# Second cross-attention: inverse key norms through device memory, scores on four banks

## The chip, the cores and the metric

One Trainium2 chip, 8 cores, every core with its own 8 of the 64 batch elements and all the weights. Each core has TensorE (PE in the profile; its weight loads are PEld), VectorE (DVE), ScalarE (ACT), GpSimd (POOL) and SyncE (SP, which here only issues DMAs). The metric is the device time in microseconds of the slowest core, as the median of several runs. Nothing is exchanged between cores.

## The reference, cut to what matters

Two layers of cross-attention, self-attention and feed-forward over x (64 x 32 tokens x 256), with a context of 257 keys x 128. The changed part is the second cross-attention (`_L1_xattn_ref`), 16 heads of 128, where queries and keys are both RMS-normalised:

```python
q = rmsnorm((hidden_states @ Wq).reshape(B, Sq, H, D), gq)
k = rmsnorm((encoder_hidden_states @ Wk).reshape(B, Skv, H, D), gk)
scores = jnp.einsum('bqhd,bkhd->bhqk', q, k) * scale     # scale = 1/sqrt(D)
attn = jax.nn.softmax(scores, axis=-1)
out = jnp.einsum('bhqk,bkhd->bqhd', attn, v)
```

The kernel never forms the keys for the scores. It multiplies the queries by Wk's transpose and takes scores straight against the context. Each score must then be multiplied by the inverse norm of its key (one number per head and key: 16 x 2056 on a core) and by that of its query (one per row).

## The kernel before

The order of work on each engine is written out by hand: stages are Python functions that emit each engine's instructions, and engines meet at semaphores only. Eight PSUM banks of 128 x 512 words are shared by all.

**Key norms** (`KeyNorms`, L890 to L1048). During self-attention TensorE makes the keys in 68 pieces, ScalarE squares and VectorE sums them. `means`, `roots` and `inverse_root` (L1801) give `kn_inverse`, 128 keys x 17 x 16 heads. `bfloat_parts` (L182) splits it into three bf16 parts with five VectorE instructions. `turn` (L1030) turns the 17 pieces of 128 x 48 on TensorE, and ScalarE copies them to `rkT` (48 x 2056, bf16) in three instructions (L1048). This is the end of self-attention; the expert layer follows. ScalarE goes straight on to `take_xT(1)` (L1543) of the experts' routing, and SP waits for these copies (L1467) before it loads expert groups 2 and 3.

**Second cross-attention** (`xattn_batches` with `normed=True`, named l1x). A batch is one batch element, b = 0 to 7, of 4 head groups g (GQ = 4). A group puts 4 heads x 32 tokens on the 128 partitions and 257 keys along the free side. For each group:
- TensorE L773: a 48-deep bf16 product of `pick` (a 0/1 table) and `rkT` puts the inverse key norms of the right head on every partition, in bank 2 + g % 2. ScalarE L715 copies it to `l1x_rkr[g % 2]`.
- TensorE L776: the scores, in bank g % 2.
- VectorE L626: scores x norms to `l1x_prob`, with the row maximum. After two groups L629 makes the negative bias.
- ScalarE L724: the exponential with its row sum.
- VectorE L651 and L646: reciprocal, and the normalising multiplication.
- TensorE L824: 8 transposes of a batch. ScalarE L703: two copies to `l1x_pT`. TensorE L791 and L793: the two halves of probabilities x context. ScalarE L737: the result to `l1x_y`.

TensorE's order in step b is scores(b+1), products(b-1), in steps 5 and 6 half of the output projection of the first token tile (L804, 8 matmuls each), and transposes(b). VectorE's is the first two groups' products and maxima of b+1, a piece of other work, the last two groups', normalising of b+1, and another piece of other work. The other work quantises the weights of the next block: nine instructions in steps 0 to 4 (L2096, L2098, L2100, of 1536, 512 and 1024 columns). ScalarE's is the exponentials of b+1, the output copy of b-1, the first pT copy of b; the second comes with the next step. GpSimd splits the look-up weights beside it (L169 and L174, released by the exponentials).

The scores' two banks and the two `l1x_rkr` buffers are rings: a product into a bank waits until VectorE has read what was there two groups earlier.

## Time and profile before

| | us |
|---|---|
| runs shown | 523.18, 514.13, 542.88; median 523.18 |
| the profiled execution's own time | 510.29 |
| its span on the slowest core (core 3) | 508.5 |
| other cores | 497.2 (core 7) to 507.5 (core 4) |
| busy on core 3: PE, PEld, DVE, ACT, POOL | 415.3, 300.4, 341.7, 249.8, 146.5 |
| second cross-attention, core 3 | from 368.4 to about 443 |
| turning and taking of the key norms, core 3 | 257.57 to 260.15 |

Times within the program are microseconds from the first instruction of the span. A row of a timeline is start, duration, engine, line, what is written and read, and in brackets how long the engine stood idle and what released it. A row of the chain of waits is one link of the chain that ended last.

### The profile page before, as it was taken

How to read it: one execution, taken by the hardware profiler on the slowest of the kernel's cores; microseconds unless marked ns; L12 is line 12 of the kernel's file. 1: busy time of each engine (PE TensorE's matmuls, PEld its weight loads, DVE VectorE, ACT ScalarE, POOL GpSimd, SP SyncE). 2: the span in 40 equal slices, each digit the busy share in tenths (PEclk: the TensorE clock that was granted, in tenths of full speed). 3: DMA queues.
4: the chain of work that ended last, by engine and by line, in shares of the span. 5: the costliest groups of instructions: out<-in, count | busy, mean ns of one | idle time of the engine just before them, and what ended most of it. 6: DMA issues, size and time to landing. Idle time of an engine off the chain costs nothing.

```text
span 508.5 us, 6989 instructions; the slowest of 8 cores (497.2 to 508.5 us)
## 1 busy us (share of the span) xinstructions
PE 415.3 (82%) x2457; PEld 300.4 (59%) x2457; DVE 341.7 (67%) x749; ACT 249.8 (49%) x516; POOL 146.5 (29%) x145
## 2 busy tenths in 40 slices
PE   0699995996979989879879789987878998937676
PEld 0698442463747666566668779975534565715365
DVE  0898899698493969959755575526577854376452
ACT  0688563666274637624445445262476865121220
POOL 0454515346235046900001212016141332101000
PEclk9999798799798999989898999999997999956798
DMA  7992310000004005020039545090000000000000
GB/s 232 342 325 89 131 76 0 1 1 1 0 2 165 1 4 186 1 95 0 1 105 339 177 135 209 11 299 28 1 0 3 0 0 3 0 0 1 0 0 22
DMA packets 7026, 37.97 MB, mean 75 GB/s; under 512 B 2080, under 2 KB 2720, under 8 KB 4048
## 3 DMA queue, kind: packets, MB, share of 16 engines
q1 hardware_dynamic: 6704, 37.25, 21.4%
q8 instruction: 20, 0.33, 0.2%
q10 hardware_dynamic: 288, 0.27, 0.2%
q14 instruction: 14, 0.11, 0.1%
HBM read 36.21 MB, written 1.31 MB: 74 GB/s over the span
## 4 chain that ended last, share of the span: by engine, by line
PE 45%; DVE 34%; ACT 8%; issue 8%; DMA 4%; POOL 1%; DVEq 0%; SPq 0%; ACTq 0%; POOLq 0%
PE ps L201 6%; PE ps L804 5%; PE ps L203 5%; PE ps L202 5%; DVE lu_pair L364 5%; DVE kn_sums L1009 3%; DVE lut_weights L364 3%; PE ps L776 3%; DVE l0x_prob L646 3%; PE ps L1941 3%; PE ps L793 2%; DVE ex_h L1642 2%; DMA lu_index<-L_idx 2%; PE ps L791 2%; PE ps L1339 2%
## 5 line engine op out<-in xcount | busy, mean ns | idle before, releaser
L1001 ACT ACTIVATE kn_squares<-ps 128x512 f32<-128x512 f32 (+1 forms) x68 | 40.4, 598 | 26.6 <-PE ps L203 21.9
L1009 DVE TENSOR_REDUCE kn_sums<-kn_squares 128x4 f32<-128x512 f32 (+1 forms) x68 | 42.6, 675 | 9.6 <-ACT kn_squares L1001 9.6
L174 POOL TENSOR_TENSOR ex_rest<-ex_loaded,ex_head 128x768 fp32r<-128x768 f32 x12 | 22.3, 1859 | 46.9 <-ACT ex_head L1501 46.4
L219 POOL TENSOR_TENSOR rstd_all<-veps_all,minus_half 128x1 f32<-128x1 f32 x12 | 6.9, 574 | 95.2 <-DVE veps_all L213 95.1
L201 PE MATMUL ps<-kn_wk_head,kn_ctx_head 128*128 128x512 f32 (+1 forms) x68 | 30.2, 445 | 3.3 <-ACT kn_squares L1001 2.5
L348 POOL TENSOR_SCALAR lu_pair<-lu_low_bit,lu_difference,lu_table 128x536 f32<-128x536 int32 x18 | 21.1, 1178 | 32.3 <-DVE lu_pair L364 32.3
L780 PE MATMUL ps<-ctxT,QO 128*128 128x257 f32 x64 | 25.9, 492 | 3.8 <-ACT l0x_prob L724 3.8
L724 ACT ACTIVATE l0x_prob<-ps,l0x_nb 128x257 f32<-128x257 f32 x32 | 14.9, 472 | 26.1 <-DVE l0x_nb L639 26.1
L202 PE MATMUL ps<-kn_wk_rest,kn_ctx_head 128*128 128x512 f32 (+1 forms) x68 | 26.8, 394 | 0.0
L203 PE MATMUL ps<-kn_wk_head,kn_ctx_rest 128*128 128x512 f32 (+1 forms) x68 | 26.8, 394 | 0.0
L776 PE MATMUL ps<-ctxT,QO 128*128 128x257 f32 x64 | 23.5, 450 | 3.8 <-DVE l1x_mx L626 3.8
L1106 POOL TENSOR_TENSOR sa_rsin<-sa_qk,sin 128x256 f32<-128x256 f32 (+1 forms) x20 | 14.9, 776 | 35.1 <-ACT sa_qk L1237 35.1
L364 DVE COPY_PREDICATED lu_pair<-lu_bit,lu_pair 128x536 f32<-128x536 int32 x24 | 20.1, 839 | 5.6 <-ACT lu_pair L342 3.7
L201 PEld LDWEIGHTS ps<-kn_wk_head,kn_ctx_head 128*128 128x128 f32 (+1 forms) x68 | 12.3, 181 | 19.5 <-issue 9.8
L201 PE MATMUL ps<-ex_head,ex_xT_head 128*128 128x384 f32 x64 | 23.7, 370 | 0.0
L174 DVE TENSOR_TENSOR ex_hT_rest<-ps,ex_hT_head 128x384 fp32r<-128x384 f32 x16 | 8.9, 558 | 20.6 <-ACT ex_hT_head L1666 20.6
L203 PE MATMUL ps<-ex_head,ex_xT_rest 128*128 128x384 f32 x64 | 22.0, 343 | 0.0
L202 PE MATMUL ps<-ex_rest,ex_xT_head 128*128 128x384 f32 x64 | 22.0, 343 | 0.0
L342 ACT ACTIVATE lu_pair<-lu_low_bit,lu_table,lu_difference 128x536 f32<-128x536 int32 x24 | 19.5, 827 | 2.6 <-DVE lut_weights L364 2.6
L174 POOL TENSOR_TENSOR sa_wqkv_rest<-sa_wqkv_loaded,sa_wqkv_head 128x1024 fp32r<-128x1024 f32 x5 | 12.0, 2401 | 25.1 <-ACT sa_wqkv_head L884 25.1
L646 DVE TENSOR_SCALAR l0x_prob<-l0x_prob,l0x_rfl 128x256 f32<-128x256 f32 x32 | 18.7, 627 | 0.6
L724 ACT ACTIVATE l1x_prob<-l1x_prob,l1x_nb,rq 128x257 f32<-128x257 f32 x32 | 18.8, 590 | 0.5 <-DVE l1x_nb L629 0.5
(343 smaller groups left out, 1185.6 us busy)
## 6 DMA issues: line engine op xcount, KB each, us to landing
ex_loaded<-L_experts SPq DMA_DIRECT2D x8, 1152.0 KB, 7.3
sa_wqkv_loaded<-L_wqkvT SPq DMA_DIRECT2D x1, 2560.0 KB, 26.3
s_wo<-L_Wo SPq DMA_DIRECT2D x1, 2048.0 KB, 21.0
sa_wo<-L_woT SPq DMA_DIRECT2D x1, 2048.0 KB, 8.2
lw_wo<-L_Wo SPq DMA_DIRECT2D x1, 2048.0 KB, 18.8
l1q_wq<-L_WqT SPq DMA_DIRECT2D x1, 2048.0 KB, 7.5
s_wqT<-L_WqT SPq DMA_DIRECT2D x1, 1536.0 KB, 14.6
lu_index<-L_idx SPq DMA_DIRECT2D x1, 1340.0 KB, 23.7
```

What stands on the lines that cost most here:

```text
L174: return eng.tensor_tensor(rest.bitcast(F32R), src, head, ALU.subtract)
L201: eng.matmul(out, r[0][0], r[1][0], start=start, stop=False)
L202: eng.matmul(out, r[0][0], r[1][1], start=False, stop=False)
L203: return eng.matmul(out, r[0][1], r[1][0], start=False, stop=stop)
L364: eng.copy_predicated(self.value(c, to), self.bit_of(c, bit), self.value(c, other)).then_inc(self.chosen, 1)
L646: eng.tensor_scalar(prob[q][:, g, 0:CS - 1], prob[q][:, g, 0:CS - 1], factor[q][:, g:g + 1], None, ALU.mult).then_inc(sm["norm"], 1)
L724: eng.activation(prob[p][:, g, :], src, ACT.Exp, bias=nb[p][:, g:g + 1], scale=scale, accum_out=sums[p][:, g:g + 1]).then_inc(sm["exp"], 1)
L776: eng.matmul(ps[:, g % 2, 0:CS], q, ctxT, start=True, stop=True).then_inc(sm["scored"], 1)
L780: mm = eng.matmul(ps[:, g, 0:CS], q, ctxT, start=True, stop=not masked)
L804: mm = eng.matmul(ps[:, TL, D:2 * D], Y[t][:, h, :], Bw[:, h, :], start=(h == lo), stop=(h == hi - 1))
L1001: eng.activation(self.squares[n % self.RING][0:m, :], self.pl.ps[0:m, self.BANKS[n % 2], :], ACT.Square).then_inc(s["squared"], 1)
L1009: eng.tensor_reduce(self.sums[0:m, c, a * GQ:(a + 1) * GQ], self.squares[n % self.RING][0:m, :].rearrange("p (h d) -> p h d", h=GQ), AX.X, ...
```

## The change: what it does

The inverse norms stay in fp32. `turn` turns 17 pieces of 128 x 16 (four to a bank, two banks in turn) and ScalarE copies them in five instructions to `kn_rows` (16 x 2056). ScalarE's queue then issues four DMAs that store them in device memory. In the second cross-attention SP's queue reads them back: for every batch four DMAs, each of which puts one row of 4 x 257 numbers on 32 partitions, into one of three buffers of 128 x 4 x 257; the fourth and later batches wait until VectorE has read the buffer's last user. The replication products, `pick`, `rkT` and ScalarE's 32 copies are gone, and the four groups of a batch have a score bank each.

The diff, without imports and places where only a count's name changes:

```diff
@@ -179,20 +177,6 @@
     eng.wait_ge(sem, n + 1)
     rest_of(eng, src, head, rest).then_inc(sem, 1)
-def bfloat_parts(eng, src, parts, rests, sem, n):
-    left = [src, *rests]
-    for j in range(3):
-        if j > 0:
-            eng.wait_ge(sem, n + 2 * j - 1)
-            eng.tensor_tensor(left[j], left[j - 1], parts[j - 1], ALU.subtract).then_inc(sem, 1)
-            eng.wait_ge(sem, n + 2 * j)
-        eng.tensor_copy(parts[j], left[j]).then_inc(sem, 1)
@@ -559,12 +543,13 @@
     nc, ps, QO, Bw = pl.nc, pl.ps, pl.QO, pl.Bw
     SC = float(HD) ** -0.5
+    SLOTS = 3
     ctxn = pl.at(f"{name}_ctx", [P, B, 2, CD], F32, low)
     if masked:
         lastb = pl.at(f"{name}_last_key", [P, B, CD], F32, pl.end)
         last_bias = pl.at(f"{name}_last_bias", [P, B], F32, pl.end)
     if normed:
-        rkr = [pl.at(f"{name}_rkr{j}", [P, CS], F32, pl.end) for j in range(2)]
+        rkr = [pl.at(f"{name}_rkr{j}", [P, GQ, CS], F32, pl.end) for j in range(SLOTS)]
     prob = [pl.at(f"{name}_prob{j}", [P, GQ, CS], F32, pl.end) for j in range(2)]
@@ -574,13 +559,13 @@
     sm = {k: pl.sem(f"{name}_{k}") for k in (
         "ctx_in", "scored", "nb", "exp", "rinv", "norm", "turned", "pT_scalar", "attended", "out_read", "made",
-        "added", *(("rep", "rep_out", "scaled") if normed else ("mx",)), *(("rfl", "bias") if masked else ()))}
+        "added", *(("scaled", *(f"norms_in{j}" for j in range(SLOTS))) if normed else ("mx",)), *(("rfl", "bias") if masked else ()))}
     pl.attended, pl.projected, pl.all_scored = sm["attended"], sm["added"], sm["scored"]
     pl.exponentials = sm["exp"]
     ctxT_in, q_taken, q_taken_all, made_taken, free = (
         pl.ctxT_in, pl.q_taken, pl.q_taken_all, pl.made_taken, pl.batches_free)
     if normed:
-        pl.last_scores_read = (sm["rep_out"], B * GQ), (sm["scaled"], B * GQ)
+        pl.last_scores_read = sm["scaled"], B * GQ
     tile_of = P // S
@@ -596,7 +581,15 @@
         else:
             eng.wait_ge(pl.centred_stored, 16)
-            eng.dma_start(ctxn[:, :, :, :], pl.centred_dram).then_inc(sm["ctx_in"], 16)
+            eng.wait_ge(pl.rows_stored, 16 * GQ)
+            for b in range(B):
+                if b >= SLOTS:
+                    eng.wait_ge(sm["scaled"], (b - SLOTS + 1) * GQ)
+                for a in range(GQ):
+                    eng.dma_start(rkr[b % SLOTS][a * S:(a + 1) * S, :, :].rearrange("s g k -> s (g k)"),
+                                  pl.rows_dram[a, b:b + 1, :, :].rearrange("o g k -> o (g k)").to_broadcast([S, GQ * CS])).then_inc(sm[f"norms_in{b % SLOTS}"], 16)
+                if b == 0:
+                    eng.dma_start(ctxn[:, :, :, :], pl.centred_dram).then_inc(sm["ctx_in"], 16)
@@ -618,12 +611,13 @@
             p = b % 2
             for g in (2 * m, 2 * m + 1):
-                eng.wait_ge(sm["rep_out"], b * GQ + g + 1)
                 eng.wait_ge(sm["scored"], b * GQ + g + 1)
-                if g == 0 and b >= 2:
-                    eng.wait_ge(sm["turned"], b - 1)
-                apart(pl, eng)
-                eng.tensor_tensor_reduce(out=prob[p][:, g, :], in0=ps[:, g % 2, 0:CS], in1=rkr[g % 2][:, :], scale=1.0,
+                if g == 0:
+                    eng.wait_ge(sm[f"norms_in{b % SLOTS}"], 16 * GQ * (b // SLOTS + 1))
+                    if b >= 2:
+                        eng.wait_ge(sm["turned"], b - 1)
+                    apart(pl, eng)
+                eng.tensor_tensor_reduce(out=prob[p][:, g, :], in0=ps[:, g, 0:CS], in1=rkr[b % SLOTS][:, g, :], scale=1.0,
                                          scalar=-3.0e38, op0=ALU.mult, op1=ALU.max, accum_out=mx[p][:, g:g + 1]).then_inc(sm["scaled"], 1)
@@ -704,17 +698,8 @@
         def exps(b):
             p = b % 2
-            if not normed and b >= 2:
+            if b >= 2:
                 take_pT(b - 2, 1)
-            if normed:
-                for g in range(GQ):
-                    eng.wait_ge(sm["rep"], b * GQ + g + 1)
-                    if g >= 2 or b > 0:
-                        eng.wait_ge(sm["scaled"], b * GQ + g - 1)
-                    eng.activation(rkr[g % 2][:, :], ps[:, 2 + g % 2, 0:CS], ACT.Copy).then_inc(sm["rep_out"], 1)
-                    if g == 1 and b >= 2:
-                        take_pT(b - 2, 1)
             for g in range(GQ):
@@ -762,21 +747,11 @@
                 eng.wait_ge(ctxT_in, 16)
                 eng.wait_ge(q_taken, q_taken_all)
-                if normed:
-                    eng.wait_ge(pl.norms_taken, 3)
             ctxT = pl.ctxT[:, b * CS:(b + 1) * CS]
             for g in range(GQ):
                 q = QO[:, b, 4 * g:4 * g + 4, :]
-                if normed:
-                    if g >= 2 or b > 0:
-                        eng.wait_ge(sm["rep_out"], b * GQ + g - 1)
-                    eng.matmul(ps[:, 2 + g % 2, 0:CS], pl.pick[:, g, :], pl.rkT[:, b * CS:(b + 1) * CS], start=True, stop=True).then_inc(sm["rep"], 1)
-                    if g >= 2 or b > 0:
-                        eng.wait_ge(sm["scaled"], b * GQ + g - 1)
-                    eng.matmul(ps[:, g % 2, 0:CS], q, ctxT, start=True, stop=True).then_inc(sm["scored"], 1)
-                    continue
                 if b > 0:
-                    eng.wait_ge(sm["exp"], b * GQ - GQ + g + 1)
+                    eng.wait_ge(sm["scaled" if normed else "exp"], b * GQ - GQ + g + 1)
                 mm = eng.matmul(ps[:, g, 0:CS], q, ctxT, start=True, stop=not masked)
@@ -928,13 +903,15 @@
         self.wk_loaded, self.wk_rest = (pl.at(f"kn_wk_{k}", [P, NH * HD], F32, pl.squares_off + NH * HD * 4) for k in ("loaded", "rest"))
         self.squares = [pl.at(f"kn_squares{j}", [P, width], F32, pl.idx_off if j == 0 else pl.end) for j in range(self.RING)]
-        pl.rkT = pl.at("rkT", [3 * NH, R], BF16, pl.norms_off)
+        pl.rows = pl.at("kn_rows", [NH, R], F32, pl.norms_off)
         self.sums, self.inv, self.newton = (pl.at(f"kn_{k}", [P, NC, NH], F32, pl.end) for k in ("sums", "inverse", "newton"))
-        self.parts = pl.at("kn_parts", [P, NC, 3, NH], BF16, pl.end)
         pl.norms_end = pl.end
+        self.turns = -(-NC // GQ)
+        pl.rows_dram = pl.nc.dram_tensor("key_norm_scratch", (GQ, B, GQ, CS), F32, kind="Internal").ap()
         assert pl.end <= CTX_OFF
         self.s = {k: pl.sem(f"kn_{k}") for k in (
-            "wk_loaded", "wk_head", "wk_rest", "ctx_head", "ctx_rest", "keys", "squared", "summed", "root", "newton", "parts",
+            "wk_loaded", "wk_head", "wk_rest", "ctx_head", "ctx_rest", "keys", "squared", "summed", "root", "newton",
             "turned", "taken")}
@@ -1019,33 +996,34 @@
         eng.activation(self.inv[:, :, :], self.sums[:, :, :], ACT.Sqrt).then_inc(s["root"], 1)
-    def split(self, eng):
+    def inverses(self, eng):
         s = self.s
         inverse_root(self.pl, eng, self.sums[:, :, :], self.inv[:, :, :], self.newton[:, :, :], s["newton"], 0, s["root"])
-        rests = [self.sums[:, :, :], self.inv[:, :, :]]
-        bfloat_parts(eng, self.inv[:, :, :], [self.parts[:, :, j, :] for j in range(3)], rests, s["parts"], 0)
     def turn(self, eng):
         s, ps = self.s, self.pl.ps
-        eng.wait_ge(s["parts"], 5)
+        eng.wait_ge(s["newton"], 5)
         eng.wait_ge(s["squared"], self.UNITS)
         for c in range(self.NC):
-            m = self.rows(c)
-            k = c // 8
-            if c == 16:
-                eng.wait_ge(s["taken"], 1)
-            mm = eng.transpose(ps[0:3 * NH, self.BANKS[k % 2], c % 8 * P // 2:(c % 8 * P + m) // 2].bitcast(BF16),
-                               self.parts[0:m, c, :, :].rearrange("p a h -> p (a h)"), self.pl.identb[0:m, 0:m])
-            if c % 8 == 7 or c == self.NC - 1:
+            m, k, a = self.rows(c), c // 4, c % 4 * P
+            if k >= 2 and a == 0:
+                eng.wait_ge(s["taken"], k - 1)
+            mm = eng.transpose(ps[0:NH, self.BANKS[k % 2], a:a + m], self.inv[0:m, c, :], self.pl.ident[0:m, 0:m])
+            if c % 4 == 3 or c == self.NC - 1:
                 mm.then_inc(s["turned"], 1)
     def take(self, eng):
         s, ps = self.s, self.pl.ps
-        for k in range(-(-self.NC // 8)):
-            lo, hi = 8 * k * P, min(8 * (k + 1) * P, self.R)
+        for k in range(self.turns):
+            lo, hi = 4 * k * P, min(4 * (k + 1) * P, self.R)
             eng.wait_ge(s["turned"], k + 1)
-            eng.activation(self.pl.rkT[:, lo:hi], ps[0:3 * NH, self.BANKS[k % 2], 0:(hi - lo) // 2].bitcast(BF16), ACT.Copy).then_inc(s["taken"], 1)
+            eng.activation(self.pl.rows[:, lo:hi], ps[0:NH, self.BANKS[k % 2], 0:hi - lo], ACT.Copy).then_inc(s["taken"], 1)
+    def store(self, eng):
+        pl = self.pl
+        eng.wait_ge(self.s["taken"], self.turns)
+        for g in range(GQ):
+            eng.dma_start(pl.rows_dram[:, :, g, :], pl.rows[g * GQ:(g + 1) * GQ, :].rearrange("a (b k) -> a b k", k=CS)).then_inc(pl.rows_stored, 16)
@@ -1288,6 +1266,7 @@
                 norms.roots(eng)
                 norms.take(eng)
+                norms.store(eng)
         each_tile(eng, first, step)
@@ -1464,7 +1443,7 @@
         between(eng)
         eng.wait_ge(sa["added"], NT)
-        eng.wait_ge(self.pl.norms_taken, 3)
+        eng.wait_ge(self.pl.norms_taken, self.pl.norms_turns)
         self.load(eng, 2)
@@ -1777,10 +1753,9 @@
     def vector(self, eng):
         s, pl = self.s, self.pl
-        eng.wait_ge(s["gain_in"], 48)
-        eng.tensor_copy(pl.pick[:, :, :], self.pickf[:, :, :]).then_inc(s["gain"], 1)
+        eng.wait_ge(s["gain_in"], 32)
         eng.tensor_tensor(self.gain[:, :], self.gains[:, 0:1], self.gains[:, 1:2], ALU.mult).then_inc(s["gain"], 1)
-        eng.wait_ge(s["gain"], 2)
+        eng.wait_ge(s["gain"], 1)
         eng.tensor_scalar(pl.WkTg[:, :, :], pl.WkTg[:, :, :], self.gain[:, 0:1], None, ALU.mult).then_inc(s["gain"], 1)
@@ -2047,6 +2022,7 @@
             eng.dma_start(self.loaded[k][:, :], ap[f"L1_{k}T"]).then_inc(self.s["w_in"], 16)
         eng.dma_start(self.up_loaded[:, :, :], ap["L1_upT"]).then_inc(self.s["w_in"], 16)
+        eng.wait_ge(pl.rows_stored, 16 * GQ)
         for k in ("shift",):
```

How the instructions stand now. TensorE, the piece of a step of the second cross-attention from one batch's transposes to the next one's (the pair of L773 and L776 comes four times). Before:

```order
L824 MATMUL ps<-ident,l1x_prob_252 128x128 x8
L773 MATMUL ps<-rkT,pick 128x257
L776 MATMUL ps<-ctxT,QO_220 128x257
...
L791 MATMUL ps<-l1x_pT,l1x_ctx 128x512
L793 MATMUL ps<-l1x_pT,l1x_ctx 128x512
L824 MATMUL ps<-ident,l1x_prob_253 128x128 x8
```

Now:

```order
L799 MATMUL ps<-ident,l1x_prob_250 128x128 x8
L755 MATMUL ps<-ctxT,QO_217 128x257 x4
L766 MATMUL ps<-l1x_pT,l1x_ctx 128x512
L768 MATMUL ps<-l1x_pT,l1x_ctx 128x512
L799 MATMUL ps<-ident,l1x_prob_251 128x128 x8
```

The four replication products of a batch are gone; the rest stands in its old order.

ScalarE in the same stage, from one batch's exponentials to the next one's. Before:

```order
L724 ACTIVATE l1x_prob_252,l1x_sum_259<-l1x_prob_252,l1x_nb_257,rq 128x257 x4
L737 ACTIVATE l1x_y_265<-ps,ctxT 128x16x32
L703 ACTIVATE l1x_pT<-ps 128x512
L715 ACTIVATE l1x_rkr_250<-ps 128x257
L715 ACTIVATE l1x_rkr_251<-ps 128x257
L703 ACTIVATE l1x_pT<-ps 128x512
L715 ACTIVATE l1x_rkr_250<-ps 128x257
L715 ACTIVATE l1x_rkr_251<-ps 128x257
L724 ACTIVATE l1x_prob_253,l1x_sum_260<-l1x_prob_253,l1x_nb_258,rq 128x257 x4
```

Now:

```order
L709 ACTIVATE l1x_prob_250,l1x_sum_257<-l1x_prob_250,l1x_nb_255,rq 128x257 x4
L722 ACTIVATE l1x_y_263<-ps,ctxT 128x16x32
L697 ACTIVATE l1x_pT<-ps 128x512 x2
L709 ACTIVATE l1x_prob_251,l1x_sum_258<-l1x_prob_251,l1x_nb_256,rq 128x257 x4
```

The four copies ahead of a batch's exponentials are gone, and the two pT copies stand side by side.

ScalarE at the end of self-attention, from the square root of the key norms to the experts' routing. Before:

```order
L1020 ACTIVATE kn_inverse<-kn_sums 128x272
L1048 ACTIVATE rkT<-ps 48x1024 x2
L1048 ACTIVATE rkT<-ps 48x8
L1543 ACTIVATE ex_xT_157<-ps 128x256
L1569 ACT_TABLE_LOAD
```

Now:

```order
L997 ACTIVATE kn_inverse<-kn_sums 128x272
L1020 ACTIVATE kn_rows<-ps 16x512 x4
L1020 ACTIVATE kn_rows<-ps 16x8
L1026 DMA key_norm_scratch<-kn_rows 32x1x257 x4
L1522 ACTIVATE ex_xT_156<-ps 128x256
L1548 ACT_TABLE_LOAD
```

Two more copies and four DMA issues stand ahead of the routing's first instruction.

## Rows read from the trace of the kernel before

**Rows 1.** Cores: us from first to last instruction, mean granted TensorE clock.
```profile
core 3: 508.5 us, clock 0.926
core 4: 507.5 us, clock 0.909
```

**Rows 2.** The chain that ended last, 395 to 420: start us, us, what.
```profile
395.94 0.21 PE ps L773
396.15 0.63 PE ps L776 x2
...
399.31 0.86 PE ps L791 x2
...
407.24 0.87 PE ps L824 x8
```

**Rows 3.** VectorE in order of time: start us, us, line, [idle before <-releaser].
```profile
376.04 0.41 DVE L626 CUSTOM_DVE_ANT_0 l1x_prob<-ps,l1x_rkr 128x257 f32<-128x257 f32 x1
...
376.91 1.01 DVE L2096 TENSOR_SCALAR bl_qkv_f<-bl_qkv_f,bl_wscale 128x1536 f32<-128x1536 f32 x1
...
379.04 0.17 DVE L651 RECIPROCAL l1x_rinv<-l1x_sum 128x2 f32<-128x2 f32 x1 [0.23 <-ACT l1x_prob L724]
...
381.62 0.95 DVE L2098 TENSOR_SCALAR bl_qkv_f<-bl_qkv_f 128x1536 f32<-128x1536 f32 x1
382.49 0.41 DVE L626 CUSTOM_DVE_ANT_0 l1x_prob<-ps,l1x_rkr 128x257 f32<-128x257 f32 x1
...
389.26 0.47 DVE L2096 TENSOR_SCALAR bl_o_f<-bl_o_f,bl_wscale 128x512 f32<-128x512 f32 x1
391.05 0.43 DVE L626 CUSTOM_DVE_ANT_0 l1x_prob<-ps,l1x_rkr 128x257 f32<-128x257 f32 x1 [1.32 <-ACT l1x_rkr L715]
...
397.26 0.41 DVE L626 CUSTOM_DVE_ANT_0 l1x_prob<-ps,l1x_rkr 128x257 f32<-128x257 f32 x1
```

**Rows 4.** ScalarE in order of time, one batch.
```profile
393.04 0.59 ACT L724 ACTIVATE l1x_prob<-l1x_prob,l1x_nb,rq 128x257 f32<-128x257 f32 x1
...
395.38 0.67 ACT L737 ACTIVATE l1x_y<-ps,ctxT 128x512 f32<-128x512 f32 x1
395.98 0.60 ACT L703 ACTIVATE l1x_pT<-ps 128x512 f32<-128x512 f32 x1
```

**Rows 5.** Groups of instructions, 366 to 443: count, busy us, mean ns, idle before.
```profile
L715 ACT ACTIVATE l1x_rkr<-ps 128x257 f32<-128x257 f32 x32 | 12.0, 384 | 9.1 <-PE ps L773 5.5 <-DVE l1x_mx L626 3.4
```

**Rows 6.** GpSimd in order of time.
```profile
368.56 1.64 POOL L1862 TENSOR_TENSOR rq<-l1q_qs,minus_half 128x8 f32<-128x8 f32 x1 [5.22 <-DVE l1q_qs L1900]
```

**Rows 7.** Core 3, 4 us: length; busy PE, PEld, DVE, ACT, POOL; PEclk; DMA share, GB/s.
```profile
382.00:386.00 4.00, 3.04 (x6) 1.77 (x7) 2.92 (x10) 1.84 (x6) 0.00 (x0) 0.52 0.02 6
```

**Rows 8.** The replication matmuls, core 3: duration ns, first and last start.
```profile
L773 PE MATMUL ps<-rkT,pick x32: 267/281/391, 368.4 to 420.0; 48*128 48x257 bf16 x32
```

**Rows 9.** The same on core 4.
```profile
L773 PE MATMUL ps<-rkT,pick x32: 267/281/393, 368.5 to 417.4; 48*128 48x257 bf16 x32
```

**Rows 10.** The normalising multiplications by tile: ns min/median/max.
```profile
L646 DVE TENSOR_SCALAR l1x_prob<-l1x_prob,l1x_rinv x32: 342/381/927, 373.6 to 428.5; 128x256 f32<-128x256 f32 x32
```

**Rows 11.** Chain of waits, around 250.
```profile
248.71 8.86 PE ps L1339 x32
```

**Rows 12.** ScalarE in order of time, 258 to 262.
```profile
258.16 1.99 ACT L1048 ACTIVATE rkT<-ps 48x1024 bf16<-48x1024 bf16 x3 [7.77 <-PE ps L1038]
260.91 0.38 ACT L1543 ACTIVATE ex_xT<-ps 128x256 f32<-128x256 f32 x1 [0.76 <-PE ps L1538]
```

**Rows 13.** Chain of waits, around 280.
```profile
277.25 8.35 DMA ex_loaded<-L_experts
```

**Rows 14.** ScalarE's queue issuing a DMA: start us, us.
```profile
0.74 0.41 ACTq L446 DMA_DIRECT2D x_sb<-x  x1
```

**Rows 15.** SP's queue issuing a DMA.
```profile
261.55 1.63 SPq L1771 DMA_DIRECT2D lw_wo<-L_Wo  x1
```

**Rows 16.** DMA issues: KB each, median us to landing.
```profile
l0x_last_key<-ctx_last SPq DMA_DIRECT2D x1, 512.0 KB, 8.0
```

More of the change, by code:

```diff
@@ L59, in tables @@
     out["bmask"] = np.where(np.arange(4)[None, :] <= (np.arange(P) % 4)[:, None], 0.0, NEG).astype(np.float32)
-    row_head = np.arange(4)[:, None] * 4 + (np.arange(P) // S)[None, :]
-    pick = (np.arange(3 * NH)[:, None, None] % NH == row_head[None]).astype(np.float32)
-    out["pick"] = pick
     return out
@@ L1086, in self_attention @@
     attended, projected = pl.attended, pl.projected
-    pl.sa, pl.norms_taken = s, norms.s["taken"]
+    pl.sa, pl.norms_taken, pl.norms_turns = s, norms.s["taken"], norms.turns
     def each_tile(eng, first, step):
@@ L1216, in step @@
                 experts.routing(eng, 0)
-                norms.split(eng)
+                norms.inverses(eng)
                 add(t)
@@ L1648, in turn_h @@
         if k == 0:
-            eng.wait_ge(self.pl.norms_taken, 3)
+            eng.wait_ge(self.pl.norms_taken, self.pl.norms_turns)
         eng.wait_ge(self.s["gated"], k + 1)
@@ L1745, in __init__ @@
         pl.WkTg = pl.at("WkTg", [P, NH, CD], F32, pl.work_off)
-        self.pickf = pl.at("lw_pickf", [3 * NH, GQ, P], F32, pl.end)
-        pl.pick = pl.at("pick", [3 * NH, GQ, P], BF16, pl.end)
         pl.rq = pl.at("rq", [P, B, GQ], F32, pl.end)
@@ L1764, in load_gains @@
         ap = self.pl.ap
-        eng.dma_start(self.pickf[:, :, :], ap["pick"]).then_inc(self.s["gain_in"], 16)
         eng.dma_start(self.gains[:, :], ap["L1_g"]).then_inc(self.s["gain_in"], 16)
@@ L1962, in tensor @@
         eng.wait_ge(weights.s["q_in"], 16)
-        eng.wait_ge(weights.s["gain"], 3)
+        eng.wait_ge(weights.s["gain"], 2)
         eng.wait_ge(weights.s["made_s"], NH // 2)
@@ L2031, in __init__ @@
         pl.lut_off = pl.y1_off
-        pl.end = pl.norms_end
+        pl.end = pl.norms_off
         sizes = {"norm": [D], "shift": [3, P], "bmask": [4], "cos16": [16], "sin16": [16]}
@@ L2325, in turn_h @@
             if t == 0:
-                for sem, n in pl.last_scores_read:
-                    eng.wait_ge(sem, n)
+                eng.wait_ge(*pl.last_scores_read)
             eng.wait_ge(s["hq"], t + 1)
```

1 line of the change is left out of this document (added).

## The prediction, on record before the change ran

> **What bounds the kernel now.** First the spans of the cores: the slowest is core 3 at 508.5 us, and core 4 is only 1.0 behind [rows 1], so a gain counts only as far as the next core has it too. Second the chain of waits in the second cross-attention. From 395 to 420 it is TensorE alone: in each step four pairs of a replication product (0.21 us) and a score product (0.63), two halves of probabilities x context of 0.86, and eight transposes of 0.87 in all [rows 2]. That is 4 x 0.84 + 1.72 + 0.87 = 5.95 us a step. Third VectorE's timeline, for the start of each batch's product of scores and norms (from here "the start of batch b"): batch 1 at 376.04, 2 at 382.49, 3 at 391.05, 4 at 397.26 [rows 3]. The first steps are longer than 5.95 us because the two-bank rings make TensorE, ScalarE and VectorE wait in turn; the 1.32 us ahead of batch 3 is VectorE waiting for ScalarE's copy of the norms [rows 3]. Fourth the granted clock: on core 3 it was 0.52 from 382 to 386, so near the lower level, 1.2 GHz [rows 7], after TensorE had been waiting in these first steps. Core 3 needs 51.6 us from its first to its last replication product [rows 8], core 4 48.9 [rows 9].
>
> **Removed from the stage.** TensorE loses 32 x 0.21 = 6.7 us, if each lies on its path, and its steps come down to 4 x 0.63 + 1.72 + 0.87 = 5.11 us. ScalarE loses 32 copies, 12.0 us [rows 5]; it keeps four exponentials in 2.34 us (393.04 to 395.38), an output copy of 0.60 and two pT copies of at most 0.60 [rows 4], about 4.1 us a step, so it is not the bound. VectorE loses nothing. A pair of groups costs it 0.87 us (376.04 to 376.91), normalising a batch 2.58 (379.04 to 381.62), a piece of other work 0.87 at 1536 columns (381.62 to 382.49) [rows 3]; I take 0.4 at 512 columns, from the duration of 0.47 less the overlap with its neighbour [rows 3], and 0.65 between the two at 1024. Its steps without waits are 2 x 0.87 + 2.58 = 4.3 us and 0.8 to 1.7 more in steps 0 to 3. So VectorE paces steps 0 to 3, and TensorE the rest.
>
> **The new starts, worked out.** Batch 0 cannot start before the query norms, which GpSimd finishes at 368.56 + 1.64 = 370.20 [rows 6]; so the ScalarE copies that went ahead of it win nothing there. Two pairs take VectorE to 371.9; the second exponential of batch 0 ends at about 372.5, as no copies stand before it, and normalising takes it to 375.2 for batch 1. Step 0 is 0.87 + 0.87 + 0.87 + 2.58 + 0.87 = 6.1, batch 2 at 381.3. Step 1 has 0.87 and 0.4 of other work, 5.6: batch 3 at 386.9. Step 2 has twice 0.4, 5.1: batch 4 at 392.0. In step 3 the second pair ends after 0.87 + 0.65 + 0.87, at 394.4, and the last exponential 1.2 later. Then ScalarE's output copy and first pT copy, 1.2 together, let TensorE start its products at 396.8, and with 1.72 and 0.87 the transposes of batch 4 end at 399.4. Before they ended at 407.24 + 0.87 = 408.1 [rows 2]: 8.7 us earlier, since TensorE used to run about 4 us behind VectorE at that point and no longer does. Scores of batches 6 and 7 save 0.84 each, and one wait of about 0.4 for the pT copy goes off: 8.7 + 1.7 - 0.4 = 10.0. I counted some twenty hand-overs between engines at nothing; at 0.04 each they take back 0.8 (that is the size of the gaps in [rows 3], as 376.04 + 0.87 against the next start). **At the full clock the stage is 9.2 us shorter on core 3.**
>
> **The clock.** The stalls of the first steps become shorter but do not vanish: TensorE works 5.1 of 5.6 to 6.1 us. I expect the half-speed stretch to fall into one of these steps again on most cores. Its worth is 51.6 - 48.9 = 2.7 us [rows 8, 9]. Core 3 already pays that. Core 4 does not, so its gain is 9.2 - 2.7 = 6.5 without, and 3.8 with a costlier stretch. From 507.5 that is 501.0 to 503.7, from 508.5 on core 3 499.3 to 502.0. The slowest of eight then stands near 502.8, **5.7 us below** 508.5.
>
> **The end of the key norms.** TensorE's 32 output products run from 248.71 to 257.57 and are the chain [rows 11]; the five VectorE instructions that split the norms end before that and their removal is worth nothing. After that come turning and taking. Before, the copies were 1.99 us from 258.16, and ScalarE took up the routing at 260.91 [rows 12]. Now 17 fp32 transposes at 0.87 / 8 = 0.11 [rows 2] and four copies of 16 x 512 at about 0.55 (the pT copies, 0.60 with overlap [rows 4]) and a small one follow each other: the last ends at about 260.4. SP's wait for them ends 0.3 us later than before. Then ScalarE issues four DMAs. Its queue took 0.41 for one [rows 14], so 1.6, and the routing starts at about 262.1, 1.2 late. The ends: nothing if issues overlap other waiting, and 4 x 1.63 = 6.5 by the longest issue in the trace [rows 15], which would be 6 us late. I take 0.41, the row from the same queue. This delay mostly runs into a wait: the experts stand 8.35 us at 277.25 for a load [rows 13] that is behind the other weight loads in the same queues, and these start 0.3 late, not 1.2. I charge 0.5 (ends 0.3 and 1.2). The `pick` cast and its load are gone, 0.4 us on VectorE amid the experts; I take 0.2.
>
> **The row transfers.** The first three batches' rows are asked for at the start of the query stage, some 30 us ahead. Batch b + 3 can be asked for once VectorE has read batch b: four issues of 0.4 us, then the landing. Three steps less the reading take 13.6 us or more (from 371.9 to 386.9 it is 15). The nearest row is `l0x_last_key`, 512 KB, one row of 4 KB written to all 128 partitions: 8.0 us to landing [rows 16], and a batch's four transfers move 514 KB. So 9.6 of 13.6, and I cost them at nothing; the cover is 4 us. SP has nothing behind these waits but the last stores. The Trainium skill ("SBUF — State Buffer", section "A bandwidth-pool intuition that's wrong (but worth ruling out)") gives about 22.5 GB/s for one port of the memory's crossbar. If all copies of a row had to come through one port, that would be an estimated 23 us for a batch, and the sum would come out at 523.18 - 5.4 + 2 x (23 - 12) = 539.8; the 8.0 us of the trace speak against it.
>
> **Sum.** -5.7 + 0.5 - 0.2 = -5.4 us. The profiled execution's own time goes from 510.29 to 504.9. The median of the runs shown is 12.9 above that execution, and single runs differ by up to 28.8, so I put the same difference under the median: 523.18 - 5.4 = **517.8**.
>
> **Rivals.**
> - *Contention on VectorE.* The normalising multiplications take 342 ns at best and up to 927 [rows 10]; the long ones stand beside GpSimd's splits. Now a step has the same GpSimd work in less time. If each of 28 multiplications of batches 1 to 7 costs 0.12 more, 3.4 go, and -2.0 is left: 521.2. For it: VectorE becomes the pacer in half the steps. Against: the work per batch is the same, so my 2.58 already holds it. The Trainium skill has the mechanism ("SBUF — State Buffer", "SBUF: two separate sides"): VectorE and GpSimd share a port pair under an exclusive lock, so a step can wait for a GpSimd instruction but not share with it. 0.17.
> - *The DMA issues on ScalarE* cost 1.63 each and are not hidden: 6.0 - 0.5 more than charged, 523.3. 0.07.
> - *No costlier clock stretch,* and a core 3 like the rest: the whole 9.2, with 0.3 charged: 514.3; with the first steps also at full clock throughout on the slowest core (another 2.7) 511.6. 0.22 together, of which 0.12 is under 512.7.
> - *Rows land late.* Decides from a landing of 12 us; there are two turns of the ring (batches 3 and 6), each L - 12. At L = 20 it is 16 us: 523.18 - 5.4 + 16 = 533.8, slower than before. For it: all eight cores read small rows at once, and nothing in this stage of the trace shows such a load. Against: 8.0 us. 0.06.
> - The forecast, -4 to -7: 0.48.
>
> **Range and chances.** The range is 504 to 527. Below it takes in the third rival (511.6) and the case that the new runs lie like the profiled execution and not 12.9 above it (504.9 and up); above it the second rival (523.3) and a few microseconds of the runs' scatter. Left out are the late rows and a median as slow as 542.88. The difference that a measurement of this kernel can tell from none is about 2%, 10.5 us. Faster by more: 0.13, from the third rival. Slower by more: 0.06. Within: 0.81.
>
> **What would show it.** In the changed profile: no wait of VectorE for the row transfers (right) or one ahead of batch 3 and batch 6 (late rows); batch starts near 375, 381, 387, 392 on core 3; a TensorE step of 5.1 us from batch 5 on; score products end about 42.4 us after the first one at full clock, 45 with a stretch at half; a normalising of a batch that takes clearly more than 2.58 us would be the contention; four issues of ScalarE's queue near 261, and the routing's first copy 1.2 us after its old distance from the turning. I am wrong if the stage gives less than 4 us on the slowest core, or if a core spends over 6 us more elsewhere.

## The result, and the profile of the changed kernel

The changed kernel took **510.48 us** (median of six executions, 506.41 to 533.94), the kernel before 517.51 beside it. The ratio is 0.9896, with a 95% interval of 0.9851 to 0.9941, so it is about 1% faster and inside the 2% that count as no change. Four of the six executions, the profiled one among them, ran with the cores of one die slower and at a lower clock; ratios, intervals and the last column of the table below leave such executions out. Two later comparisons on other chips gave 0.990 (0.9838 to 0.9962) and 0.9874 (0.9814 to 0.9934). The stages are compared as means over the eight cores, and for the changed kernel there are three profiled executions.

The head of the page (the slowest core, 6):

```profile
span 507.1 us, 6870 instructions; the slowest of 8 cores (493.3 to 507.1 us)
...
PE 413.8 (82%) x2424; PEld 303.0 (60%) x2425; DVE 340.5 (67%) x743; ACT 240.1 (47%) x486; POOL 146.9 (29%) x145
...
PE 39%; DVE 36%; ACT 8%; issue 8%; DMA 6%; ACTq 1%; POOL 1%; SPq 0%; DVEq 0%
...
l1x_rkr<-key_norm_scratch SPq DMA_DIRECT2D x32, 128.5 KB, 3.0
```

The share of ACTq on the chain went from 0% to 1%: that is ScalarE's queue, issuing the four stores. The 32 row transfers land 3.0 us after their issue (median). Those of the first three batches, issued 28 us and more ahead of their use and among other loads, take 7 to 14 us each in this profile; the later ones take 2.2 to 3.3. For the stage, VectorE's products of scores and norms on the same core, each the first of its batch (start, length, what, [idle before <- releaser]):

```profile
375.42 0.43 DVE L620 CUSTOM_DVE_ANT_0 l1x_prob<-ps,l1x_rkr 128x257 f32<-128x257 f32 x1 [1.89 <-POOL rq L1837]
...
380.40 0.41 DVE L620 CUSTOM_DVE_ANT_0 l1x_prob<-ps,l1x_rkr 128x257 f32<-128x257 f32 x1
...
386.72 0.41 DVE L620 CUSTOM_DVE_ANT_0 l1x_prob<-ps,l1x_rkr 128x257 f32<-128x257 f32 x1
...
392.56 0.41 DVE L620 CUSTOM_DVE_ANT_0 l1x_prob<-ps,l1x_rkr 128x257 f32<-128x257 f32 x1
...
397.79 0.41 DVE L620 CUSTOM_DVE_ANT_0 l1x_prob<-ps,l1x_rkr 128x257 f32<-128x257 f32 x1
```

The first waits for GpSimd's query norms, as it did before [rows 6]. None of the others waits for anything; the 1.32 us of [rows 3] ahead of batch 3 are gone, and no wait for rows has come. TensorE, on the same core:

```profile
380.87 3.81 PE L755 MATMUL ps<-ctxT,QO 128*128 128x257 f32 x8
...
391.99 1.10 PE L766 MATMUL ps<-l1x_pT,l1x_ctx 128*128 128x512 f32 x2 [1.91 <-ACT l1x_pT L697]
392.92 1.02 PE L768 MATMUL ps<-l1x_pT,l1x_ctx 128*128 128x512 f32 x2
393.78 1.04 PE L799 MATMUL ps<-ident,l1x_prob 128*128 128x128 f32 x8
394.65 1.90 PE L755 MATMUL ps<-ctxT,QO 128*128 128x257 f32 x8
397.25 1.10 PE L766 MATMUL ps<-l1x_pT,l1x_ctx 128*128 128x512 f32 x2 [0.70 <-ACT l1x_pT L697]
...
410.59 3.62 PE L779 MATMUL ps<-Bw,l1x_y 128*128 128x256 f32 x16
```

The 1.90 us of eight score matmuls (four groups) hold the end of the last one, which overlaps what follows. Where the next product follows at once, the distance is 1.74, as on core 4 of a kernel below ("GpSimd behind"):

```profile
406.77 1.90 PE L756 MATMUL ps<-ctxT,QO 128*128 128x257 f32 x8
408.51 1.02 PE L767 MATMUL ps<-l1x_pT,l1x_ctx 128*128 128x512 f32 x2
```

That is 0.43 a group. Before, a pair was 0.84 [rows 2]. So TensorE needs 1.74 + 1.72 + 0.87 = 4.33 us a step and stands still for the rest, 1.91 and 0.70 us here. The chain of waits of this core lies on VectorE and on ScalarE's exponentials from the start of the stage until 408.8, and on TensorE behind that:

```profile
407.60 0.57 ACT l1x_y L722
408.17 0.49 ACT l1x_pT L697
408.66 0.14 issue
408.80 1.10 PE ps L766 x2
409.89 0.86 PE ps L768 x2
```

VectorE stands idle for 3.9 us of the stage on every core, 3.4 of them for the half-projection; before, it was 9.0 to 11.5 us. The half-speed stretch is still there (eight score matmuls took 3.81 us; the granted clock from 380 to 384 was 0.63), but VectorE's starts show nothing of it: the stage is 41.6 to 41.9 us on every core. Before, it was 47.8 to 50.7.

The end of the key norms, in the chain of waits of core 6:

```profile
258.65 1.13 ACT kn_rows L1020 x3
...
259.80 1.22 ACTq L1026
...
261.06 0.63 ACTq L1026
...
261.72 0.62 ACTq L1026
...
262.38 0.62 ACTq L1026
...
263.05 0.38 ACT ex_xT L1522
```

The four issues hold ScalarE for 3.2 us before it takes up the routing. By milestones, means over the eight cores of a profiled execution, in us ("key end": from the start of ScalarE's first copy of turned norms to the start of its first routing copy; "to experts' end": from the same start to the start of the last expert activation; "stage": start of the first to start of the last product of scores and norms on VectorE; "runs": mean over the cores of the timed executions, less that of the kernel before on the same chip, with its standard error):

| kernel | key end | to experts' end | stage | runs |
|---|---|---|---|---|
| before | 2.74 | 64.1 | 49.2 | |
| changed (three profiles) | 5.80, 5.84, 5.81 | 66.7, 67.2, 66.4 | 41.7, 41.8, 41.8 | -6.4 +- 1.2, -7.2 +- 0.7 |
| stores by SP | 3.60 | 66.1 | 41.7 | -6.8 +- 0.6 |
| stores late | 3.60 | 65.5 | 41.8 | -7.5 +- 0.5 |
| product kept | 5.84 | 66.5 | 44.2 | -4.1 +- 0.5 |
| two banks | 5.81 | 66.6 | 44.8 | -3.5 +- 0.5 |
| GpSimd behind | 5.80 | 66.5 | 40.9 | -7.5 +- 0.7 |
| the same on before | | | 48.1 | -1.3 +- 0.5 |
| SP and GpSimd | 3.60 | 68.0 | 40.9 | -6.3 +- 0.7 |
| GpSimd behind, gap filled | 5.84 | 66.8 | 39.7 | -7.9 +- 0.5 |
| all three | 3.60 | 64.8 | 39.7 | -9.9 +- 0.6 |

In segments the change is -7.5 in the stage, -0.3 in the transposes and products just behind it, +2.6 up to the experts' end: -5.2. The timed runs have 6.4 to 7.2. The 1 to 2 us between the two are not placed; the kernel before has one profile only.

### The profile page after: what moved, and what is told of

Its sections match the earlier page's. It is cut to its first block, busy times and chain, and to the rows that moved or that the text cites. A ratio compares the mean times of both kernels' runs of the same rounds, so it can differ in the third digit from the quotient of the medians.

```text
span 507.1 us, 6870 instructions; the slowest of 8 cores (493.3 to 507.1 us)
## 1 busy us (share of the span) xinstructions
PE 413.8 (82%) x2424; PEld 303.0 (60%) x2425; DVE 340.5 (67%) x743; ACT 240.1 (47%) x486; POOL 146.9 (29%) x145
## 4 chain that ended last, share of the span: by engine, by line
PE 39%; DVE 36%; ACT 8%; issue 8%; DMA 6%; ACTq 1%; POOL 1%; SPq 0%; DVEq 0%
PE ps L185 6%; PE ps L779 5%; PE ps L187 5%; PE ps L186 5%; DVE lu_pair L348 4%; DVE kn_sums L986 4%; DVE lut_weights L348 3%; DVE l0x_prob L640 3%; DMA lu_index<-L_idx 3%; PE ps L1916 3%; DMA ex_loaded<-L_experts 3%; DVE ex_h L1621 2%; PE ps L755 2%; PE ps L1318 2%; PE ps L766 1%
## 5 line engine op out<-in xcount | busy, mean ns | idle before, releaser
L755 PE MATMUL ps<-ctxT,QO 128*128 128x257 f32 x128 | 45.5, 471 | 5.5 <-ACT l0x_prob L709 4.4
L755 PEld LDWEIGHTS ps<-ctxT,QO 128*128 128x128 f32 x128 | 24.0, 217 | 13.7 <-ACT l0x_prob L709 5.6
L640 DVE TENSOR_SCALAR l0x_prob<-l0x_prob,l0x_rfl 128x256 f32<-128x256 f32 x32 | 22.9, 757 | 0.6
L1916 PE MATMUL ps<-l1q_xT,l1q_wq 128*128 128x256 f32 x64 | 18.5, 418 | 0.9 <-DVE l1q_xT L1847 0.9
## 6 DMA issues: line engine op xcount, KB each, us to landing
l1x_rkr<-key_norm_scratch SPq DMA_DIRECT2D x32, 128.5 KB, 3.0
```

The lines of the kernel that those rows point to most:

```text
L640: eng.tensor_scalar(prob[q][:, g, 0:CS - 1], prob[q][:, g, 0:CS - 1], factor[q][:, g:g + 1], None, ALU.mult).then_inc(sm["norm"], 1)
L755: mm = eng.matmul(ps[:, g, 0:CS], q, ctxT, start=True, stop=not masked)
L1916: mm = eng.matmul(ps[:, h % 2, 0:ST], wq[:, c, h * HD:(h + 1) * HD], xT[:, c, :], start=(c == 0), stop=(c == KC - 1))
```

## The experiments

My theory was that VectorE paces the stage after the change (its own work decides when the next batch starts), that TensorE's saving beyond that is idle time, that the wider ring counts by itself, and that the four DMA issues cost what they take. Rivals: TensorE's removed products are the gain, one for one; the issues are hidden; the rows set the pace.

**The changed kernel again.** No edit; twice, as a base.

> The changed kernel again, as the base for the others on the same chip. Both theories: the time within 0.5% of its first (ratio to the kernel before 0.985 to 0.994), the stretch from the first to the last product of scores and norms on VectorE 41.7 us (49.2 before), the time from the last key chunk's accepted transposes to the next transposed piece about 3 us longer than before.

Ratio 0.990, stage 41.8, key end 5.84: as expected.

> The changed kernel once more, as the base on the chip of the next three. The stage 41.7 us, the key-norm end 5.8, the wait for the experts' loads below 1 us on the mean of the cores; the mean over the cores 6 to 6.6 us below that of the kernel before.

Ratio 0.9874, stage 41.8, key end 5.81, wait for the loads 0.16 us; -7.2 on the mean of the cores, a little more than written.

**The replication product kept.**

```
+                if normed:
+                    eng.matmul(ps[:, g, 0:CS], pl.identb[0:B, b:b + 1].to_broadcast([B, P]), pl.maskb[:, :], start=True, stop=True)
                 mm = eng.matmul(ps[:, g, 0:CS], q, ctxT, start=True, stop=not masked)
```

> A replication product of the old size (bf16, 8 deep, 128x257) is issued again on TensorE before each of the 32 score products, and overwritten by it; ScalarE's copies and the old ring stay away. Theory (VectorE paces steps 0 to 4 after the change, TensorE waits 0.7 to 1.9 us a step): most of it fills TensorE's waits, the stage grows by 1 to 4 us, from steps 5 to 7 and from what a step's 1.6 us exceeds its wait. Rival (the gain is TensorE's removed products, at 0.41 each): the stage grows by 13 us. At the 0.21 of the prediction it would be 6.7.

This product is 8 deep and goes to the bank of the scores, where the old one was 48 deep and had a bank of its own; both take 0.21 us (below, and [rows 2]). The stage grew by 2.4 us and the transposes by 0.4, the runs by 2 to 3; ratio 0.9918 (0.988 to 0.9955). The chain of waits of core 3 shows what such a product costs:

```profile
398.20 0.21 PE ps L756
398.41 0.63 PE ps L757 x2
399.05 0.21 PE ps L756
399.26 0.63 PE ps L757 x2
```

Again 0.84 for a pair where a score product alone takes 0.43. So the bf16 product costs 0.21 itself and lengthens the fp32 product behind it by 0.20: 0.41 in all, 13.1 us for 32. Of these 13.1 only 2.8 came back in time, and they lie at the end: on core 0 of the second profile of the changed kernel and of this one batch 6 starts 33.55 us after batch 0 in both, and batch 7 is 1.1 us late. That settles for VectorE as the pacer up to the start of batch 6, and against "one for one". Why the fp32 product is longer there is not shown: in number type, depth and weights the two products differ all at once.

**Scores on two banks, rows by DMA.**

```
-                if b > 0:
-                    eng.wait_ge(sm["scaled" if normed else "exp"], b * GQ - GQ + g + 1)
-                mm = eng.matmul(ps[:, g, 0:CS], q, ctxT, start=True, stop=not masked)
+                if normed:
+                    if g >= 2 or b > 0:
+                        eng.wait_ge(sm["scaled"], b * GQ + g - 1)
...
+                mm = eng.matmul(ps[:, g % 2 if normed else g, 0:CS], q, ctxT, start=True, stop=not masked)
```

> The norms still come as rows by DMA, but the scores of the second cross-attention use two banks in turn, as before the change, so that a score product waits for VectorE's product of two groups earlier. Theory (the wider ring lets TensorE run its four score products of the next batch while VectorE normalises, without it TensorE has two ahead): the third and fourth product of each batch wait for VectorE, 0.5 to 0.9 us a batch are lost on VectorE's side, the stage grows by 4 to 7 us, to 46 to 49. Rival (the gain came from the removed products and copies alone): the stage stays within 1 us of 41.7.

The stage is 43.7 to 43.9 us on four cores and 45.3 to 46.2 on the others, mean 44.8: 3.1 more, between the two expectations, so the ring counts but less than I wrote. Where it goes, on core 3 (us in total, times, longest):

```profile
PE ps L758 <- DVE l1x_mx L620: 10.5, 8, 2.6
...
DVE l1x_prob L620 <- PE ps L758: 0.8, 3, 0.3
```

TensorE stands 10.5 us for the ring, VectorE hardly for TensorE. The loss of this core lies in the last steps, where TensorE paces and its second pair of scores now waits: batch 6 still starts 33.6 us after batch 0, as on most cores of the changed kernel, and the 2 us come behind it. Core 0 is one of the longer ones:

```profile
372.90 3.63 PE L758 MATMUL ps<-ctxT,QO 128*128 128x257 f32 x8 [1.32 <-DVE l1x_mx L620]
```

Four groups took 3.63 us, and the granted clock was 0.54 meanwhile. Batch 1 starts 6.4 us after batch 0 there and not 5.0, batch 3 19.3 and not 17.1: with less slack the half-speed stretch is paid again.

What the removal of ScalarE's 32 copies gave by itself no run separates. The kept product and the two banks cost 2.8 and 3.5 us, transposes included; the change as a whole gave 7.8.

**One buffer for the rows.** `SLOTS = 1` instead of 3.

> One buffer for the rows of norms instead of three, so a batch's four transfers are asked for only when VectorE has read the batch before. Theory (a transfer lands 3.0 us after its issue, the last of four is issued about 2 us after the first, and VectorE wants it about 2.6 us after the last read): 2 to 3 us of waiting on VectorE in each of seven batches, the stage at 56 to 62. Rival (the rows come as slowly as the prediction feared, 8 us): 6 us a batch, the stage above 80.

This kernel ran once (515.47 us), so its time says little; its profile has the stage at 46.4 (mean of the cores), far less than either. On core 1:

```profile
364.66 1.69 SPq L589 DMA_DIRECT2D l1x_rkr<-key_norm_scratch  x4
```
```profile
368.83 0.43 DVE L620 CUSTOM_DVE_ANT_0 l1x_prob<-ps,l1x_rkr 128x257 f32<-128x257 f32 x1 [0.81 <-issue]
```

Issue to use takes 4.2 us and not 5 (the four issues take 1.69, and a transfer lands 2.7 after its own), and VectorE wants the rows 3.4 us after the first issue and not 2.6. So it waits 0.4 to 1.35 a batch on this core, in batches 1 to 6. With three buffers the issue is 14 us and more ahead of the use: the rows are free.

**The stores issued by SP**, after its loads of the output weights.

```
-                norms.store(eng)
...
         after(eng)
+        self.pl.store_rows(eng)
```

> The four DMAs that store the inverse key norms are issued by SP's queue, behind its loads of the output weights, instead of by ScalarE. Theory (ScalarE's four issues of 3.20 us stand exposed in front of the routing): the key-norm end comes back by 2.5 to 3.1 us, the whole kernel by about 2.6, so 0.5% faster than the changed kernel, the stage of the batches the same (41.7). Rival (the issues are hidden behind the load wait of 8.35 us as the prediction had it): the end comes back by 3 us in its place, but the wait for the load grows by as much, and the whole gains 0 to 0.5 us.

Neither. The key end came back by 2.24 us, but only 0.6 was left at the experts' end. The experts' loads were waited for 1.7 us on the mean of the cores (0.2 to 0.6 in the three changed profiles); on core 0:

```profile
ACT ex_head L1481 <- DMA ex_loaded<-L_experts: 2.4, 1, 2.4
```

and on core 3 TensorE's work fell otherwise into a stretch at half clock: first this kernel, then the changed one, from 262 to 266 (length; busy PE, PEld, DVE, ACT, POOL; granted clock; DMA share, GB/s):

```profile
262.00:266.00 4.00, 3.92 (x14) 3.95 (x15) 2.24 (x6) 1.23 (x2) 0.00 (x0) 0.50 1.03 409
```
```profile
262.00:266.00 4.00, 2.53 (x9) 2.56 (x10) 1.95 (x7) 1.22 (x2) 0.00 (x0) 0.50 1.10 385
```

The granted clock of 0.50 is the lower level, 1.2 GHz, in both; in the four microseconds ahead TensorE had been busy for 0.81 and 2.42 us. In the first it is busy throughout, with 14 matmuls, in the second for 2.53 us with 9. Part of the time won may have gone into slower matmuls in this way; one core does not show that for the others.

**GpSimd's pieces behind the normalisings.** In the traces of both kernels a pair of normalisings takes 1.1 to 1.3 us when GpSimd works beside it and 0.62 in the last batches, where it does not. GpSimd's pieces are released by the exponentials, as the normalisings are.

```
-            eng.wait_ge(pl.exponentials, (n + 1) * B * GQ // self.PIECES)
+            if n < 12:
+                eng.wait_ge(pl.normalised, (n // 2 + 1) * GQ)
+            else:
+                eng.wait_ge(pl.exponentials, (n + 1) * B * GQ // self.PIECES)
```

> The changed kernel with one wait moved: GpSimd's pieces 0 to 11 of other work (cast and subtraction, 2.4 us a batch) are released by the end of a batch's normalisings and not by its exponentials, so they no longer run beside the normalisings. Theory (VectorE paces the stage, and a pair of normalisings takes it 1.10 to 1.28 us beside GpSimd and 0.62 alone): about 1.1 us less in each of six batches on VectorE, of which TensorE's own step of 4.33 us and the exponentials let through two thirds: the stage falls from 41.7 to 36 to 38 us, the kernel by 3.5 to 5.5. Rival (the pair's time comes from something else, or TensorE paces): the pairs stay at 1.1 to 1.3, the stage at 41 to 42. Third: the slowing only moves to the products of scores and norms, which would grow from 0.42; stage 40 to 42.

The mechanism is right and the yield was wrong. Normalisings on core 4 (ns min/median/max), the changed kernel and then this one:

```profile
L640 DVE TENSOR_SCALAR l1x_prob<-l1x_prob,l1x_rinv x32: 343/382/919, 377.5 to 424.0; 128x256 f32<-128x256 f32 x32
```
```profile
L641 DVE TENSOR_SCALAR l1x_prob<-l1x_prob,l1x_rinv x32: 346/352/355, 370.7 to 416.3; 128x256 f32<-128x256 f32 x32
```

All 32 now run at full pace, yet the stage fell by 0.9 and not by 3.7 to 5.7. VectorE's timeline and GpSimd's on this core:

```profile
377.27 0.17 DVE L646 RECIPROCAL l1x_rinv<-l1x_sum 128x2 f32<-128x2 f32 x1 [0.62 <-ACT l1x_prob L710]
377.47 0.62 DVE L641 TENSOR_SCALAR l1x_prob<-l1x_prob,l1x_rinv 128x256 f32<-128x256 f32 x2
378.00 0.95 DVE L2078 TENSOR_SCALAR bl_qkv_f<-bl_qkv_f 128x1536 f32<-128x1536 f32 x1
...
379.68 0.39 DVE L624 SCALAR_TENSOR_TENSOR l1x_nb<-l1x_mx,rq 128x2 f32<-128x2 f32 x1
```
```profile
378.15 1.07 POOL L167 CAST lf_head<-lut_weights 128x268 fp32r<-128x268 f32 x1 [2.50 <-DVE l1x_prob L641]
```

A new wait of up to 0.62 us a batch for the second pair's exponentials took the place of most of the saving: they need 1.2 us after the second maxima, and the slow normalisings had covered that. VectorE's idle time in the stage went from 3.9 to 7.2 us. The rest is given back where the two engines meet now (the 0.16 us instruction that makes the negative bias takes 0.39, GpSimd's cast 1.07 and not 0.41). The durations read as if one stood still while the other works. The Trainium skill ("SBUF — State Buffer", section "SBUF: two separate sides") has this as an exclusive lock on a port pair that VectorE and GpSimd share, which an instruction of VectorE with two operands in that memory, or in a fast mode with two ports, needs. The trace agrees with the lock, and with what does not need it too: the products of scores and norms, which read one operand from PSUM, stayed at 410 to 426 ns in this kernel although the pieces now run beside them.

**The same on the kernel before.**

> The kernel before, with GpSimd's pieces released in the same way. Theory (there TensorE, with its replication products, runs behind VectorE from batch 4 on): only the first four batches can gain, the stage falls from 49.2 by 0 to 2.5 us, the kernel by as much. Rival (VectorE paced the kernel before as well, and the change's gain has nothing to do with it): the stage falls by 4 to 6 us.

Ratio 0.9957 (0.9933 to 0.9982); the stage 48.1, 1.2 less. By its size this decides nothing: the same edit took 0.9 out of the changed kernel, where VectorE does pace. That VectorE did not pace most of the old stage is shown by the chain of waits of core 3 before. It is TensorE's without a break from 382.96 to 425, the window's end, but for 0.4 us:

```profile
402.96 0.64 PE ps L776 x2
403.61 0.04 DVEq L159
403.64 0.27 DVE l1x_prob L626
...
403.98 0.70 PE ps L776 x2
```

**Stores by SP and GpSimd behind.**

> Both edits together on the changed kernel: the stores issued by SP's queue, and GpSimd's pieces behind the normalisings. Theory (the two places are independent, and of the 3 us of issues only 0.5 to 1 comes back because the experts' loads are then waited for): 0.5 to 1 us better than the one edit of GpSimd's alone. Rival (the load wait was chance): 2 to 3 us better than it.

Neither: the key end 2.2 shorter, the wait for the experts' loads 2.4 us, in all no gain over the edit of GpSimd's alone that the runs could show (-6.3 against -7.5, errors 0.7).

**The stores late on ScalarE.**

```
-                norms.store(eng)
...
+            if k >= self.UNITS - GQ:
+                self.pl.store_rows(eng, k - self.UNITS + GQ)
```

> ScalarE still issues the four stores, but one each in the last four units of the experts, where it has nothing else to do. Theory (where the stores went by SP's queue, the experts' loads were waited for 1.7 to 2.4 us because the whole chain reached them earlier, whoever issues the stores): the key-norm end 3.6 instead of 5.8, the wait for the loads 1.5 to 2.5 instead of 0.5, in all 0 to 1 us gained from there to the end of the experts. Rival (SP's queue delayed the loads itself): the wait stays at 0.5 and 2.2 us are gained.

In between: the wait for the loads 1.1 us, 1.3 gained up to the experts' end (65.5 against 66.4 to 67.2), 2.0 with the same edit in the last kernel (64.8). The kernel before, where the routing starts early too, waits 1.0 us. So part of the loads' wait comes with the earlier arrival whoever issues. That another part came with SP's queue is likely from 1.7 and 2.4 against 1.1 and 0.8 in the last kernel, but these are single profiles whose cores differ by 2 us and more, and the timed runs do not tell the two placements apart. Which of the other transfers the loads then meet I can't say from these traces; that stays open.

**The gap filled.** VectorE's third piece of other work goes between the two pairs of normalisings.

```
                 if m == 1 and between:
                     between()
                 eng.wait_ge(sm["exp"], b * GQ + 2 * m + 2)
```

> GpSimd's pieces behind the normalisings, and in four batches VectorE's piece of other work between the two pairs of normalisings instead of behind them. Theory (with GpSimd out of the way VectorE waits 0.62 us for the second pair's exponentials, and this wait took the gain): the pieces of 0.42 to 0.95 us fill it, 4 times 0.42 to 0.62 = 2.1 us, so the stage comes down from 40.9 to 38.6 to 39.3. Rival (TensorE or the wait for the transposed probabilities paces by now): the stage stays above 40.3.

The stage is 39.7 on every core: 1.2 of the 2.1 us. Core 3:

```profile
376.31 0.48 DVE L2078 TENSOR_SCALAR bl_o_f<-bl_o_f,bl_wscale 128x512 f32<-128x512 f32 x1
377.02 0.17 DVE L648 RECIPROCAL l1x_rinv<-l1x_sum 128x2 f32<-128x2 f32 x1 [0.23 <-ACT l1x_prob L712]
```

A piece of 0.48 leaves a wait of 0.23, and behind a piece of 0.95 no wait is left, but it is longer than the gap.

**All three.**

> The late stores and both edits of the stage on the changed kernel. Theory: the stage 38.6 to 39.3, the key-norm end 3.6 with 1.5 to 2.5 of wait for the loads; together 2.5 to 4 us below the changed kernel, the ratio to the kernel before 0.979 to 0.985. Rival (the edits take from one another): less than 1 us below the changed kernel.

503.63 us against 514.26, **ratio 0.9795 (0.9752 to 0.9839)**: about 2% below the kernel before (the interval leaves open on which side of 2%) and 2.7 to 3.5 us below the changed one on the mean of the cores. The stage 39.7 (as in the kernel with the gap filled), the key end 3.60, the loads' wait 0.8 and so less than written. It beats both kernels. The longest wait of VectorE left in the stage is 3.3 us for the half-projection of the first tile, in front of batch 6's normalising. To add that tile later was not tried.

## Why the prediction was right, and where it was wrong

**Sum and time.** The forecast was -5.4 us, the ratio gives 1.04% of 517.5, also 5.4. But two steps were wrong and made up for each other, which was luck: the stage gave 7.5 to 7.8 on the mean of the cores instead of 5.7, the key-norm end took 2.6 instead of 0.3 to 0.5. The absolute time of 517.8 was 7.3 too high, because it was hung on a median of three executions (523.18), where six executions of the kernel before, these three among them, gave 517.51. That is 5.7 of the 7.3. The case that the runs lie nearer to the profiled execution was in the range and was the one that came.

**Who paces.** I said VectorE in steps 0 to 3 and TensorE after that at 5.11 us a step. The failed term is "TensorE loses 32 x 0.21": it lost 32 x 0.41, its step is 4.33, and VectorE paces through step 4. What TensorE sets is only the last part, with the half-projection of 3.6 us. I read 0.63 in [rows 2] as the price of a score product; it is the price of one behind a bf16 product.

**Batch starts.** From batch 0: 5.0, 11.1, 16.7, 21.8 us predicted; 5.0, 11.3, 17.1, 22.4 measured, the transposes of batch 4 at 30.3 instead of 29.2. VectorE's durations of before carried over, as they should when it paces. The 42.4 us forecast from the first score product's start to the last one's end, at full clock, were TensorE's; there the trace has 43.1 to 43.4.

**The clock.** The step "core 4 pays 2.7 for a costlier stretch" did not come. The stretch did (3.81 us for eight score matmuls), but it falls on an engine with slack. I had priced a slower TensorE on cores where I had just said that VectorE paces. That was a fault of logic. Core 4, at 48.0 us before, fell to 41.9, 6.1 instead of the 3.8 charged; core 3 fell from 50.7 to 41.6, 9.0 where 9.2 was forecast at the full clock. The rival "no costlier stretch" was right on this point.

**The key-norm end.** Three faults. The four issues took 1.22, 0.63, 0.62 and 0.62 on core 6, 3.2 with their gaps (3.1 to 3.7 over the cores), against 4 x 0.41 from [rows 14]; the rival's 1.63 from [rows 15] was too high as well. With the stores moved away the routing still starts 0.9 us later than before (3.60 against 2.74), where 0.3 was forecast for turning and copying: ScalarE's copies end 0.4 later, and then it waits 1.2 us for TensorE's transposes of the routing, on core 3 of that kernel. So the issues added 2.2 of the 3.1 us. And the cover was not there: [rows 13] has 8.35 us because the chain counts a transfer's whole flight once something waits for its end. ScalarE itself waited 2.5 us there on core 3, 1.0 on the mean of the cores. Of the delay of 3.1 about 0.5 was hidden, and that wait fell to 0.2 to 0.6.

**The rows.** Free, as costed, and by a wide margin: from batch 3 on 2.2 to 3.3 us to landing, not 8.0. The first three batches' took 7 to 14 us, with 28 us and more of cover. The 128.5 KB of one transfer in 3.0 us are 43 GB/s; the estimate of 23 us a batch, made from one port's rate in the Trainium skill ("SBUF — State Buffer", "A bandwidth-pool intuition that's wrong (but worth ruling out)"), does not hold for these copies.

**Contention.** As a change it did not come: a batch's normalising stayed at 2.6 us (from 377.75 to 380.40), as the argument against that rival said. It was in the 2.58 from the start. Taking it out, with the gap filled, brought the stage down by 2.0 us more, the most of all edits tried.
